# Attention×V of a transformer block issued two key tiles behind its scores instead of one

**Trace summary.** One profiled execution on the slowest core, in us unless ns is written; L12 is line 12 of the kernel. 1 busy time (PEld: TensorE's weight loads), 2 busy tenths in 40 slices (PEclk: granted clock), 3 DMA queues, 4 the chain that ended last, 5 costly groups with the idle time before them and its releaser, 6 DMA issues.

```text
span 3514.4 us, 50254 instructions; the slowest of 8 cores (3494.1 to 3514.4 us)
## 1 busy us (share of the span) xinstructions
PE 2736.2 (78%) x19760; PEld 1518.0 (43%) x19760; DVE 786.9 (22%) x1606; ACT 1708.0 (49%) x2273; POOL 271.2 (8%) x288
## 2 busy tenths in 40 slices
PE   3467776948787878787878886387469999999998
PEld 0223333414444444444444443232146565656565
DVE  0132221443030303030303002568011111111101
ACT  0033341007777777777777887745123232323231
POOL 1000001300000000000000000045000000000101
PEclk7578888969999999999999998589689999999999
DMA  6621112210000010101010001446931010101010
GB/s 93 113 64 66 60 60 48 77 68 7 31 7 31 6 33 4 34 4 34 4 34 4 10 7 40 111 147 207 161 66 43 31 43 31 43 31 43 31 43 25
DMA packets 93165, 175.28 MB, mean 50 GB/s; under 512 B 49923, under 2 KB 49923, under 8 KB 89862
## 3 DMA queue, kind: packets, MB, share of 16 engines
q0 software_dynamic: 25920, 88.09, 10.4%
q1 hardware_dynamic: 67014, 83.95, 8.1%
HBM read 151.05 MB, written 58.72 MB: 60 GB/s over the span
## 4 chain that ended last, share of the span: by engine, by line
PE 56%; ACT 17%; DMA 8%; DVE 8%; issue 7%; SPq 3%; ACTq 0%; DVEq 0%; POOL 0%; POOLq 0%
ACT expT L790 15%; PE pu L1265 13%; PE py L1293 13%; PE qk L781 7%; PE pdn L581 6%; PE avA L808 4%; SPq L49 3%; PE avB L808 2%; PE pv L547 2%; PE pv L551 2%; DMA x_scr<-x_sb 2%; DMA kT<-kT_scr 2%; DMA wmod_sb<-wmod 2%; PE avC L808 2%; DVE ao_ch L845 1%
## 5 line engine op out<-in xcount | busy, mean ns | idle before, releaser
L790 ACT ACTIVATE expT<-qk,Bneg 128x1024 bf16<-128x1024 f32 x1024 | 1094.9, 1114 | 288.9 <-PE qk L781 288.4
L781 PE MATMUL qk<-qT,kT 128*128 128x512 bf16 x2048 | 614.8, 385 | 0.5 <-ACT Bneg L760 0.5
L1276 ACT ACTIVATE g_sb<-pu,b1pT 128x256 bf16<-128x256 f32 x512 | 243.7, 476 | 610.6 <-PE pu L1265 610.6
L808 PE MATMUL avA<-v_aug,expT 128*128 128x129 bf16 x3072 | 343.0, 220 | 202.4 <-ACT expT L790 201.8
L808 PEld LDWEIGHTS avA<-v_aug,expT 128*128 128x128 bf16 x3072 | 198.4, 97 | 637.2 <-issue 617.2
L1265 PE MATMUL pu<-h2T,w_sb 128*128 128x256 bf16 x4096 | 452.9, 272 | 1.6 <-ACT h2T L1248 1.3
L1293 PE MATMUL py<-w_sb,g_sb 128*128 128x512 bf16 x2048 | 444.6, 379 | 0.0
L1265 PEld LDWEIGHTS pu<-h2T,w_sb 128*128 128x128 bf16 x4096 | 366.9, 97 | 88.3 <-issue 2.2
L808 PE MATMUL avB<-v_aug,expT 128*128 128x129 bf16 x3072 | 346.0, 222 | 0.2 <-DVE ao_ch L845 0.2
L1293 PEld LDWEIGHTS py<-w_sb,g_sb 128*128 128x128 bf16 x2048 | 199.8, 98 | 237.9
L808 PE MATMUL avC<-v_aug,expT 128*128 128x129 bf16 x2048 | 286.8, 222 | 5.8 <-DVE ao_ch L845 5.8
(11 more groups left out here) (192 smaller groups left out, 1960.0 us busy)
## 6 DMA issues: line engine op xcount, KB each, us to landing
x_tiles<-x SPq DMA_DIRECT2D x64, 512.0 KB, 4.0
x_scr<-x_sb POOLq DMA_DIRECT2D x32, 512.0 KB, 4.9
w_sb<-w POOLq DMA_DIRECT2D x8, 2048.0 KB, 58.1
x1f<-x_scr SPq DMA_DIRECT2D x16, 1024.0 KB, 5.8
out<-x2st SPq DMA_DIRECT2D x32, 512.0 KB, 2.9
wmod_sb<-wmod POOLq DMA_DIRECT2D x24, 512.0 KB, 5.5
qT_scr<-qstg POOLq DMA_DIRECT2D x64, 128.0 KB, 2.1
kT_scr<-qstg POOLq DMA_DIRECT2D x64, 128.0 KB, 2.1
```

The costliest lines, as they stand in the source:

```text
L781: p.emit("tensor", lambda e, pp=pp, kt=kt, qc=qc, half=half, qT=qT, kTs=kTs: e.matmul(qk_ps[pp][:, half * 512:(half + 1) * 512], kTs[:, kt ...
L790: p.emit("scalar", lambda e, pp=pp, ppe=ppe, h=h: e.activation(expT[:, ppe * QCW:(ppe + 1) * QCW], qk_ps[pp][:, :], AF.Exp, scale=ISQ, bia ...
L808: p.emit("tensor", lambda e, ti=ti, off=off, j=j, kt=kt, ppe=ppe, h=h, fib=fib: e.matmul(av_ps[ti][:, off:off + 129], expT[:, ppe * QCW + ...
L1276: p.emit("scalar", lambda e, ppu=ppu, mt=mt: e.activation(g2_sb[:, mt * SBW:(mt + 1) * SBW], p_u[ppu][:, :], AF.Gelu, bias=b1pT[:, mt:mt + ...
```

**Old kernel.**

| what | value |
|---|---|
| median of 3 runs | 3523.17 us (3514.14 to 3757.89) |
| profiled execution | 3515.94 us; span of the core shown 3514.4 us |
| TensorE busy, span | 78% |
| ScalarE busy, span | 49% |
| first to last start of an exp | 775.0 to 2171.2 us |
| all exps, line 790 | 1024, busy 1094.9 us, mean 1114 ns; ScalarE idle just before them 288.9 us, 288.4 of it ended by scores |
| TensorE busy, granted clock, at 1200 to 1300 us (attention) | 83%, 1.00 |
| TensorE busy, granted clock, at 2900 to 3000 us (feed-forward) | 99%, 1.00 |

**Computes.**

```python
h = _layernorm(x) * (1 + ca) + sa
q = h @ Wq + bq; k = h @ Wk + bk; v = h @ Wv + bv
scores = jnp.einsum('bhqd,bhkd->bhqk', q, k) / jnp.sqrt(jnp.float32(HD))
attn = jax.nn.softmax(scores, axis=-1)
out1 = jnp.einsum('bhqk,bhkd->bhqd', attn, v1)
out2 = jnp.einsum('bhqk,bhkd->bhqd', attn, v2)
attn_out = out1 - lam * out2
...
x = x + ga * (0.2 * normed(attn_out) @ Wo + bo)
x = x + gb * ffn(_layernorm(x) * (1 + cb) + sb)
```

**Modification.** In the loop over key tiles, the AV that follows the scores of tile kt is that of tile kt − 2 instead of kt − 1; the two AVs that are left over come after the loop. Buffers, instructions and their number stay as they are.

```diff
             for kt in range(NT):
                 emit_qk(kt, g0 + kt, qc)
-                if kt >= 1:
-                    emit_av(kt - 1, g0 + kt - 1, qc)
+                if kt >= 2:
+                    emit_av(kt - 2, g0 + kt - 2, qc)
                 next(nxt, None)
+            emit_av(NT - 2, g0 + NT - 2, qc)
             emit_av(NT - 1, g0 + NT - 1, qc)
             gidx = g0 + NT
```

**Estimate beforehand.** The prediction took ScalarE's exp, 1.00 us a tile, to bound plain blocks: 25 × 6.5 = 162 us saved, plus 14 in first blocks, 176 off 3523 gives 3347, say 3350 us; 8 in 10 between 3318 and 3402.

**Effect.** New time over old: 0.9523, so faster.

The changed kernel takes 3349.57 us (median), the kernel before beside it 3518.25 us: a ratio of 0.9523, 95% interval 0.9508 to 0.9538. That is 168.7 us less; the forecast was 3350 us. (Some executions of either kernel are disturbed and longer; the ratio leaves them out.) The profiled execution of the changed kernel took 3349.03 us, with a span of 3347.2 us on the core shown.

A forecast was written before the change was run, and what follows sets the result against it.

The forecast's parts named there:

- the forecast had 162: Plain query blocks, attention: 25 blocks each lose 6.5 us, 162 us in all.
- Exp is the limit of a plain tile: Plain query block: ScalarE becomes the limit, exps back to back following each other by 1.00 us a tile.
- The forecast's sum for a block: Plain query block: 32 × 1.00 + 1.29 + 0.11 (end of the last exp) = 33.5 us, 6.5 less than before.
- TensorE fits beneath it: Plain query block: TensorE needs 0.44 us for scores and 0.45 for an AV, 0.89 per tile.
- The strongest objection in the prediction: Plain tiles: TensorE's wait after an exp isn't hidden, near 1.20 us a tile, about 3490 us; within 2%: chance 0.06.
- The edge of a block stays: Between query blocks: ScalarE's wait of 1.29 us stays, as the last AV still waits for the last exp.
- The mis-sized term: First block of the other seven heads: gains little, 2 us counted for each, 14 together.
- VectorE's chain of squares, copies and maxima: First block of a head: this chain, with TensorE waiting in it, is why three tiles take 4.31 us.
- The clock held: Clock: should hold, since the feed-forward keeps 1.00 with TensorE 99% busy.

**Why the prediction was right.**

**The main cause.** Before, TensorE's queue held, ahead of the next scores, the AV (the product of exp's result with V) that waited for the exp just finished; so after every second exp ScalarE had to wait for that AV and the scores, 0.28 us a pair of tiles. ScalarE's timeline of the kernel before, from the third exp of a plain block on:

```profile
1229.50 2.12 ACT L790 ACTIVATE expT<-qk,Bneg 128x1024 bf16<-128x1024 f32 x2 [0.84 <-PE qk L781]
1231.90 2.12 ACT L790 ACTIVATE expT<-qk,Bneg 128x1024 bf16<-128x1024 f32 x2 [0.28 <-PE qk L781]
```

With AV one tile further back the scores go first, the AV runs under the next exp, and exps follow each other without a gap. A plain query block of 32 tiles takes 33.56 us instead of 40.0, and there are 25 of them: summed from block start to block start in the two traces they lost 162.6 us, where the forecast had 162. That is nearly all of the 168.7 us by which the kernel got shorter (3518.25 to 3349.57 us). Two runs show that it was this wait, and not the amount of TensorE's work: with half of AV left out, the kernel in the old order took 3440.53 us (from 3518.91) and the block 36.81 us, while in the new order it took 3346.91 us and the block 33.60 us, as with all of AV.

**Exp is the limit of a plain tile, at 1.00 us.** The prediction read 1.00 us from a pair of exps (2.12 us together, 1.12 one alone), not from the mean length of one (1114 ns), and not from the busy time over the count (1094.9 / 1024 = 1.07 us, in which half of the exps had nothing after them to overlap with). With the exps in an unbroken row the trace gives 32.27 us for 32, 1.00 us each. That was the step on which the size hung: by 1.07 us a block would have lost 4.4 us (40.0 − 32 × 1.07 − 1.4) and not 6.5. The forecast's sum for a block, 32 × 1.00 + 1.29 + 0.11, is 33.40 us, though it stands as 33.5; the traces give 32 × 1.003 + 1.29 + 0.17, which is 33.56, the last exp sticking out by 0.17 us. The Trainium skill, in "ScalarE: Activation LUTs", section "Rules for kernel authors", gives a budget of about 0.3 us for an ACTIVATE whose bias is a [128,1] operand, as here, plus 0.83 ns for each element, which would be 1.15 us here by way of an estimate. The trace agrees within 3% for an exp alone (1.12 us); for exps in a row the measured 1.00 us decides.

**TensorE fits beneath it.** The prediction gave TensorE 0.89 us a tile. With exp cut to half of its columns the kernel took 3252.96 us and the tiles followed each other at 0.885 us. So the margin under exp is 0.12 us a tile. The strongest objection in the prediction was that TensorE's wait after an exp isn't hidden, so that a tile stays near 1.20 us (about 3490 us; its terms, 0.89 + 0.15 + 0.15 us a tile, come to some 3496). It did not happen: a tile took 1.00 us, and with AV three tiles behind instead of two the kernel took 3352.34 us, no less.

**The edge of a block stays.** The prediction carried over the 1.29 us that ScalarE stands idle between two blocks, and the trace has 1.29 us again. The last AV still waits for the last exp, and the next block's scores stand behind it. The changed kernel's timeline at such an edge, all engines:

```profile
1179.00 0.33 PE L808 MATMUL avA<-v_aug,expT 128*128 128x129 bf16 x3 [0.39 <-ACT expT L790]
...
1179.45 1.03 PE L781 MATMUL qk<-qT,kT 128*128 128x512 bf16 x4
...
1180.15 7.14 ACT L790 ACTIVATE expT<-qk,Bneg 128x1024 bf16<-128x1024 f32 x7 [1.29 <-PE qk L781]
...
1181.40 0.59 PE L781 MATMUL qk<-qT,kT 128*128 128x512 bf16 x2 [0.92 <-ACT expT L790]
```

And the kernel before at such an edge:

```profile
1225.85 1.03 PE L781 MATMUL qk<-qT,kT 128*128 128x512 bf16 x4
...
1227.91 0.33 PE L808 MATMUL avA<-v_aug,expT 128*128 128x129 bf16 x3 [1.04 <-ACT expT L790]
...
1228.81 0.59 PE L781 MATMUL qk<-qT,kT 128*128 128x512 bf16 x2
```

In both orders the scores of two tiles go out together (four matmuls). What moved is the third tile's scores: before, they stood behind the block's first AV and started at 1228.81 us, 0.90 us after it; now they go ahead of it, at 1181.40 us. So the second gap of the old order, 0.84 us before a block's third exp, is gone. The prediction's sum had this without saying it.

**The mis-sized term: the first block of a head.** The prediction counted 2 us for each of seven, 14 us together; the traces give 0.8 us each (the seven took 395.0 us before and 389.6 after, from the first exp of a head to that of its second block), which is less than these blocks differ among themselves in one trace (54.0 to 56.7 us after). The reason it gave, that VectorE's chain of squares, copies and maxima paces this block, is borne out: three tiles take 4.31 us before and after, and also 4.31 us with exp of half the columns. One round of that chain in the changed kernel (timeline, all engines):

```profile
1119.38 0.68 DVE L731 COPY nrow<-p_pr 1x512 f32<-1x512 f32 x1 [0.63 <-PE p_pr L725]
...
1120.16 0.67 DVE L736 TENSOR_REDUCE bnd<-nrow 1x1 f32<-1x512 f32 x1
...
1120.94 0.68 DVE L731 COPY nrow<-p_pr 1x512 f32<-1x512 f32 x1
...
1121.72 0.68 DVE L736 TENSOR_REDUCE bnd<-nrow 1x1 f32<-1x512 f32 x1
...
1122.32 0.67 DVE L717 TENSOR_TENSOR sq_scr<-kT 128x1024 bf16<-128x1024 bf16 x1
...
1123.69 0.68 DVE L731 COPY nrow<-p_pr 1x512 f32<-1x512 f32 x1 [0.70 <-PE p_pr L725]
```

Five operations of VectorE, one after the other, and its wait for the helper matmul `p_pr` make the 4.31 us from 1119.38 to 1123.69 us. TensorE's wait there only changed its name: its wait for VectorE's squares rose from 79.8 to 111.8 us while that for exp went away. These blocks hold one more wait that the order of AV doesn't touch: the first square of each chain waits for the load of the next head's keys, 67.3 us in eight waits before and 63.7 after (the first of the eight lies ahead of attention).

The sum came out closer than its terms. It was 162 + 14 = 176 us from a median of 3523 us, rounded up to 3350; measured were 168.7 us from 3518.25, and the traces give 162.6 + 5.4 = 168.0 us. The plain blocks were right by their mechanism; that the total fell within 1 us was luck: the 8 us too much in the first blocks were made up by the higher start and the rounding. The clock held, as forecast: 1.00 in plain blocks with TensorE 96% busy instead of 83%.

**A reading of the gap that would have misled.** The Trainium skill, in "Perfetto Trace Analysis", section "Optimization Strategy", says that consistent bubbles can mean that buffers for the next tile are lacking. Here the same gap came back every 2.40 us, and buffers were not the cause: it went away with the same two PSUM and three SBUF buffers. A fourth SBUF buffer was tried only in the new order, with one more tile of distance, and changed nothing there (3352.34 us); more buffers in the old order were not tried. The same section's other advice, to find which instruction releases the wait and make that start sooner, is what the change comes to.

**What to carry to other kernels.**

When two engines hand tiles to and fro, look in the queue of the one that feeds for an instruction that waits for the other and stands ahead of the next feed; if buffers allow it to come one tile later, its length leaves the other engine's wait. Price such a change by the interval of back-to-back instructions, and check that the feeding engine's own work per tile (0.89 us here) lies under it (1.00 us). Blocks that a third engine paces gain next to nothing (0.8 of some 56 us here): count them apart, near zero, however much waiting the change takes from the other two.

**What the runs showed of the hardware that was not expected.**

The recorded length of an exp grew while the stage got faster: the median of one went from 1116 to 1168 ns, and the mean from 1114 to 1147 ns, though they followed each other every 1.00 us. So in the unbroken rows some 0.16 us of an exp's record lies under its neighbour's (1.168 − 1.003 us), and lengths can't be added up: 1024 × 1147 ns = 1175 us, where ScalarE's busy time for them is 1048.0 us. With half of AV left out in the old order, where exps touched but came only every 1.08 us, the median stayed at 1113 ns. Why the record grows in the faster rows the runs don't show.
